# Rotating the queries on VectorE alone, with gains on latents, a one-product centring, another load order and rewritten queues

## The edit

- The rotation of the queries is four VectorE operations; GpSimd's two are gone, and with them its stages.
- The diagonal matrix, its product and the copy of its result are gone. The gains (two columns, times the score scale) are applied when ScalarE copies the turned latents out of PSUM, in two activations instead of one copy, and when VectorE forms the remainder.
- For the centring of the feed-forward weights, VectorE first adds the two halves of the weights, and TensorE makes one product of the sum instead of two that accumulate, into the other score bank.
- The first rotary load goes ahead of the first query and key weights, and the output weights are loaded in two halves.
- The queues of the four engines are in a new order (the beginnings of two and all of the third are shown; ScalarE's is left out).

```diff
     "tensor": """
         fill.0.6 fill.0.8 fill.0.13 fill.0.15 fill.0.24 fill.0.2 fill.0.18 fill.0.19 fill.0.11 turn_x_f.0.0
-        fill.0.25 turn_x_f.1.0 route_f.0.0 route_f.1.0 gains.0.0 base_f.0.0 center.0.0 turn_h_f.0.0 base_f.1.0
-        turn_h_f.1.0 lora_f.0.0 lora_f.1.0 absorb.0.0 turn_x_q.0.0 absorb.1.0 turn_x_q.1.0 qkv.0.0 qkv.1.0
+        fill.0.25 turn_x_f.1.0 route_f.0.0 route_f.1.0 base_f.0.0 base_f.1.0 turn_h_f.0.0 center.0.0
+        turn_h_f.1.0 lora_f.0.0 lora_f.1.0 turn_x_q.0.0 absorb.0.0 absorb.1.0 turn_x_q.1.0 qkv.0.0 qkv.1.0
         latents.0.0 center.0.1 latents.1.0 chunk.0.0 absorb.0.1 absorb.1.1 chunk.1.0 absorb.0.2 absorb.1.2
-        keys.0.0 chunk.0.1 turn_q.0.0 absorb.0.3 absorb.1.3 turn_q.1.0 chunk.0.2 scores.0.0 keys.1.0 chunk.0.3
-        turn_q.0.1 chunk.1.1 wvo.0.0 turn_q.0.2 turn_p.0.0 scores.0.1 turn_q.0.3 scores.0.2 chunk.1.2 scores.0.3
-        turn_q.1.1 scores.1.0 chunk.1.3 scores.1.1 turn_p.0.1 wvo.0.1 values.0.0 values.0.1 wvo.0.2 turn_p.0.2
-        scores.1.2 turn_q.1.2 scores.1.3 turn_p.0.3 wvo.0.3 values.0.2 values.0.3 turn_p.1.0 scores.1.4
-        project.0.0 scores.1.5 turn_q.1.3 turn_p.1.1 project.0.1 turn_p.1.2 scores.1.6 turn_x_b.0.0 turn_p.1.3
...
+        keys.0.0 chunk.0.1 turn_q.0.0 absorb.0.3 absorb.1.3 turn_q.1.0 chunk.0.2 scores.0.0 turn_q.0.1 chunk.0.3
+        turn_q.0.2 scores.0.1 keys.1.0 chunk.1.1 scores.0.2 turn_q.0.3 chunk.1.2 scores.0.3 turn_q.1.1
+        scores.1.0 chunk.1.3 scores.1.1 turn_p.0.0 wvo.0.0 values.0.0 wvo.0.1 turn_p.0.1 scores.1.2 scores.1.3
+        turn_p.0.2 turn_q.1.2 values.0.1 wvo.0.2 wvo.0.3 turn_p.0.3 turn_q.1.3 scores.1.4 scores.1.5 turn_p.1.0
+        values.0.2 values.0.3 turn_p.1.1 project.0.0 scores.1.6 turn_p.1.2 project.0.1 turn_p.1.3 values.1.0
...
     """,
     "vector": """
-        norm_f.0.0 norm_f.0.1 norm_f.1.0 shift_f.0.0 norm_f.1.1 shift_f.1.0 gains.0.0 gate_f.0.0 gate_f.0.1
+        norm_f.0.0 norm_f.0.1 norm_f.1.0 norm_f.1.1 shift_f.0.0 gains.0.0 shift_f.1.0 gate_f.0.0 gate_f.0.1
         gate_f.0.2 gate_f.1.0 gate_f.0.3 gate_f.1.1 gate_f.0.4 gate_f.0.5 gate_f.1.2 gate_f.0.6 gate_f.1.3
-        gate_f.1.4 gate_f.1.5 gate_f.1.6 center.0.0 add_f.0.0 norm_q.0.0 norm_q.0.1 add_f.1.0 norm_q.1.0
-        norm_q.1.1 raw.0.0 absorb.0.0 raw.1.0 latents.0.0 center.0.1 latents.1.0 key_rotary.0.0 key_rotary.1.0
-        rotate.0.0 keys.0.0 absorb.0.1 keys.1.0 rotate.1.0 absorb.0.2 absorb.0.3 keys_low.0.0 rotate.0.1
-        scores.0.0 turn_q.1.0 rotate.0.2 invert.0.0 scale_p.0.0 rotate.0.3 keys_low.1.0 scores.0.1 rotate.1.1
-        scores.0.2 invert.0.1 scores.0.3 invert.0.2 scale_p.0.1 scale_p.0.2 rotate.1.2 wvo.0.0 scores.1.0
-        turn_q.1.1 scores.1.1 invert.0.3 scale_p.0.3 invert.1.0 scale_p.1.0 o.0.0 wvo.0.1 rotate.1.3 wvo.0.2
-        scores.1.2 turn_q.1.2 invert.1.1 wvo.0.3 scale_p.1.1 scores.1.3 invert.1.2 o.0.1 scale_p.1.2 invert.1.3
...
+        gate_f.1.4 gate_f.1.5 gate_f.1.6 add_f.0.0 add_f.1.0 center.0.0 norm_q.0.0 norm_q.0.1 absorb.0.0 raw.0.0
+        norm_q.1.0 pair.0.0 raw.1.0 latents.0.0 key_rotary.0.0 norm_q.1.1 latents.1.0 keys.0.0 key_rotary.1.0
+        rotate.0.0 absorb.0.1 center.0.1 rotate.1.0 absorb.0.2 rotate.0.1 absorb.0.3 turn_q.1.0 rotate.0.2
+        scores.0.0 keys.1.0 rotate.0.3 keys_low.0.0 scores.0.1 rotate.1.1 scores.0.2 invert.0.0 keys_low.1.0
+        scale_p.0.0 scores.0.3 invert.0.1 scale_p.0.1 rotate.1.2 turn_q.1.1 scores.1.0 rotate.1.3 invert.0.2
+        scores.1.1 invert.0.3 scale_p.0.2 scale_p.0.3 wvo.0.0 scores.1.2 wvo.0.1 turn_q.1.2 scores.1.3
+        invert.1.0 scale_p.1.0 invert.1.1 scale_p.1.1 o.0.0 wvo.0.2 wvo.0.3 turn_q.1.3 scores.1.4 scores.1.5
...
         gate_b.1.6 add_b.0.0 add_b.1.0
     """,
     "gpsimd": """
-        norm_f.0.0 norm_f.1.0 norm_q.0.0 rotary_w.0.0 norm_q.1.0 rotary_w.0.1 rms.0.0 rms.1.0 rotate.0.0
-        rotate.1.0 rotary_w.0.2 rotary_w.0.3 rotate.0.1 rotate.0.2 rotate.0.3 rotate.1.1 rotate.1.2 rotate.1.3
-        norm_b.0.0 norm_b.1.0
+        norm_f.0.0 norm_f.1.0 rotary_w.0.0 norm_q.0.0 rms.0.0 norm_q.1.0 rms.1.0 rotary_w.0.1 rotary_w.0.2
+        rotary_w.0.3 norm_b.0.0 norm_b.1.0
     """,
...
             load(qkv_wt[:], qkv_w, qkv_w_loaded)
+            load(rotary_raw[:, :, 0:4], rotary_in[:, :, 0:4], rotary_loaded[0])
             load(qb_nope[:, 0:4], qb_nope_in[:, 0:4], qb_nope_loaded[0])
             load(wk_raw[:], wk, wk_loaded)
-            load(rotary_raw[:, :, 0:4], rotary_in[:, :, 0:4], rotary_loaded[0])
             load(rotary_raw[:, :, 4:8], rotary_in[:, :, 4:8], rotary_loaded[1])
             load(consts[:, C_MASK:C_ALL], consts_in[:, C_MASK:C_ALL], tables_loaded)
             load(qb_nope[:, 4:8], qb_nope_in[:, 4:8], qb_nope_loaded[1])
             load(qb_nope[:, 8:16], qb_nope_in[:, 8:16], qb_nope_loaded[2])
             load(rotary_raw[:, :, 8:16], rotary_in[:, :, 8:16], rotary_loaded[2])
             load(wv_raw[:], wv, wv_loaded)
-            load(wo_t[:], wo_t_in, wo_loaded)
+            load(wo_t[:, 0:8], wo_t_in[:, 0:8], wo_loaded[0])
+            load(wo_t[:, 8:16], wo_t_in[:, 8:16], wo_loaded[1])
...
-            def rotate(t, c):
-                n = SEQ.index((t, c))
-                pool.wait_ge(tables_loaded, 16)
-                pool.wait_ge(chunk_out, n + 1)
-                nc.gpsimd.tensor_tensor(qr1[:, n % 2], qnat[:, n % QBUF, :, KL:KD],
-                                        cos_t[:, t, :].unsqueeze(1).broadcast_to([P, HG, DR]), ALU.mult).then_inc(qr1_ready, 1)
-                pool.wait_ge(qr1_ready, n + 1)
-                pool.wait_ge(qr2_ready, n + 1)
-                nc.gpsimd.tensor_tensor(qnat[:, n % QBUF, :, KL:KD], qr1[:, n % 2], qr2[:, n % 2], ALU.add).then_inc(rot_ready, 1)
-
...
-            def query_gains():
-                act.wait_ge(gqs_psum, 1)
-                nc.scalar.copy(gqs[:], score_ps[0][:, 0:2 * P]).then_inc(gqs_ready, 1)
-
...
             def latents(t):
                 act.wait_ge(latents_psum, t + 1)
-                nc.scalar.copy(qlT[:, :, tile_cols(t)], side_ps["f"][t][:, 0:2 * P].rearrange("p (k s) -> p k s", k=2))\
-                    .then_inc(latents_hi, 1)
+                act.wait_ge(gq_ready, 1)
+                for part in range(2):
+                    nc.scalar.activation(qlT[:, part, tile_cols(t)], side_ps["f"][t][:, part * P:(part + 1) * P], ACT.Copy,
+                                         scale=gq[:, part:part + 1]).then_inc(latents_hi, 1)
 
...
             def query_gains():
 
                 dve.wait_ge(gains_loaded, 16)
-                dve.wait_ge(ident_loaded, 16)
-                nc.vector.tensor_scalar(gdiag[:, 0:P], ident, gains[:, G_Q:G_Q + 1], -SCORE_SCALE, ALU.mult, ALU.mult)
-                nc.vector.tensor_scalar(gdiag[:, P:2 * P].rearrange("p (n c) -> p n c", n=2),
-                                        ident[:, 0:QT].unsqueeze(1).broadcast_to([P, 2, QT]), gains[:, G_Q + 1:G_ALL], -SCORE_SCALE, ALU.mult, ALU.mult)\
-                    .then_inc(gdiag_ready, 1)
+                nc.vector.tensor_scalar(gq[:], gains[:, G_Q:G_ALL], -SCORE_SCALE, None, ALU.mult).then_inc(gq_ready, 1)
+
+            def pair_sum():
+
+                dve.wait_ge(route_w_loaded, 16)
+                dve.wait_ge(base_w_loaded, 16)
+                nc.vector.tensor_tensor(fw_pair[:], fw[:, 0, :], fw[:, 1, :], ALU.add).then_inc(pair_ready, 1)
 
             def center(i):
 
...
                     nc.vector.scalar_tensor_tensor(qkv_wt[:], score_ps[0][:, 0:QKV].unsqueeze(1).broadcast_to([P, KH, QKV]), -1.0 / H,
                                                    qkv_wt[:], ALU.mult, ALU.add).then_inc(centered, 1)
                     return
-                nc.vector.scalar_tensor_tensor(fw_b[:], score_ps[0][:, 0:FW].unsqueeze(1).broadcast_to([P, KH, FW]), 1.0 / H,
+                nc.vector.scalar_tensor_tensor(fw_b[:], score_ps[1][:, 0:FW].unsqueeze(1).broadcast_to([P, KH, FW]), 1.0 / H,
                                                fw[:], ALU.mult, ALU.subtract).then_inc(centered, 1)
 
...
             def latents_raw(t):
                 bank = sum_ps["f"][t]
                 dve.wait_ge(qkv_ready, t + 1)
-                dve.wait_ge(gqs_ready, 1)
-                nc.vector.tensor_tensor(raw[:, t, 0:P], bank[:, 0:P], gqs[:, 0:P], ALU.mult)
-                nc.vector.tensor_tensor(raw[:, t, P:2 * P].rearrange("p (n c) -> p n c", n=2),
-                                        bank[:, P:QL].unsqueeze(1).broadcast_to([P, 2, QT]),
-                                        gqs[:, P:2 * P].rearrange("p (n c) -> p n c", n=2), ALU.mult).then_inc(raw_ready, 1)
+                nc.vector.tensor_copy(raw[:, t, 0:P], bank[:, 0:P])
+                nc.vector.tensor_copy(raw[:, t, P:2 * P].rearrange("p (n c) -> p n c", n=2),
+                                      bank[:, P:QL].unsqueeze(1).broadcast_to([P, 2, QT])).then_inc(raw_ready, 1)
 
...
             def latents_low(t):
                 bank = side_ps["f"][t]
-                dve.wait_ge(latents_hi, t + 1)
```

(102 more changed lines are left out.)

## The computation

```python
def _layernorm(x, axis=-1, eps=1e-05): return (x - mean(x)) / sqrt(var(x) + eps)

def attn(hidden_states, ...):      # H, NH, QLORA, KVLORA, DN, DR, DV = 256, 16, 192, 64, 128, 64, 128
    q_a = hidden_states @ w_qa.T
    q = rmsnorm(q_a, g_qa) @ w_qb.T                      # 16 heads of 128 + 64
    q_nope, q_pe = (q[..., :DN], q[..., DN:])
    ckv = hidden_states @ w_kva.T
    compressed_kv, k_pe = (ckv[..., :KVLORA], ckv[..., KVLORA:])
    kv = rmsnorm(compressed_kv, g_kva) @ w_kvb.T
    k_nope, v = (kv[..., :DN], kv[..., DN:])
    q_pe = q_pe * cos + rotate_half(q_pe) * sin
    k_pe = k_pe * cos + rotate_half(k_pe) * sin
    scores = einsum([q_nope, q_pe], [k_nope, k_pe]) * (DN + DR) ** (-0.5)
    attn = softmax(where(tril, scores, min))
    return (attn @ v) @ w_o.T

def ffn(x, base_W, router_W, A, B, biases):              # R, RP, K = 64, 2, 8
    logits = repeat(sigmoid(x @ router_W.T), RP) + biases
    sparse = keep the top K of logits, else 0
    gating = sparse / sum(sparse) * K
    return x @ base_W.T + (16.0 / K) * ((x @ A.T) * gating @ B.T)

x = x + 0.5 * ffn(_layernorm(x))
x = x + attn(_layernorm(x))
x = x + 0.5 * ffn(_layernorm(x))
```

## Baseline

| what | before |
|---|---|
| measured | 80.52 us (80.52 to 80.96) |
| span of the profiled execution, slowest core | 78.1 us |
| spans of the 8 cores | 76.1 to 78.1 us, mean granted clock 0.991 to 1.000 |
| PE / DVE / ACT / POOL busy | 71.5 / 52.1 / 47.0 / 26.4 us |
| TensorE busy in the six stretches of ten us from 10 to 70 us | 9.98, 9.80, 9.66, 10.00, 10.00, 9.55 us |
| TensorE's largest waits between 9 and 61 us | 0.44 us for qkv_wt, 0.34 us for qT_lo, 0.2 us "issue" |
| VectorE busy in 40:50 and 50:60 us | 9.48 and 9.29 us |
| one rotation on GpSimd, each of two operations (128x256) | 806 and 733 ns |
| VectorE's operation on 128x256 (L682) | 420 ns, one every 0.34 us |
| issues of wk_raw and of the first rotary_raw | at 4.03 and 4.54 us |
| query and key products (L838) | 15.48 to 17.64 us on the chain that ended last |

### Its profile

How to read it: one execution, slowest core, us unless ns; L and a number is a source line. 1 busy time by engine, 2 the same in 40 slices (tenths; PEclk the granted TensorE clock), 3 DMA queues, 4 the chain that set the end, 5 groups by cost and what they waited for, 6 DMA issues and landing times.

```text
span 78.1 us, 1858 instructions; the slowest of 8 cores (76.1 to 78.1 us)
## 1 busy us (share of the span) xinstructions
PE 71.5 (91%) x610; PEld 59.1 (76%) x610; DVE 52.1 (67%) x228; ACT 47.0 (60%) x140; POOL 26.4 (34%) x52
## 2 busy tenths in 40 slices
PE   4999899999999899899999999999999999978930
PEld 4987665867778787659898779799988997948610
DVE  0091896658999066372858999999969669653830
ACT  6103411565657755885999999995988685512010
POOL 5045000599767977517330305300005200004000
PEclk9999999999999999999999999999999999999999
DMA  1779987999999820000000000000000000000011
GB/s 22 208 138 278 280 193 134 301 312 334 274 342 375 369 117 17 0 4 0 0 4 0 8 0 0 0 4 8 0 0 0 0 0 0 8 0 0 0 67 67
DMA packets 3321, 7.56 MB, mean 97 GB/s; under 512 B 560, under 2 KB 1904, under 8 KB 3184
## 3 DMA queue, kind: packets, MB, share of 16 engines
q1 hardware_dynamic: 3088, 7.31, 31.2%
q10 hardware_dynamic: 224, 0.13, 0.7%
HBM read 7.18 MB, written 0.26 MB: 95 GB/s over the span
## 4 chain that ended last, share of the span: by engine, by line
PE 72%; DMA 9%; DVE 5%; issue 4%; ACT 3%; SPq 3%; ACTq 0%
PE bank L766 15%; PE bank L930 11%; PE bank L900 9%; DMA qkv_wt<-in_qkv_w 9%; PE bank L961 7%; PE bank L866 6%; PE bank L881 5%; PE bank L976 4%; PE bank L805 3%; PE bank L785 3%; PE bank L815 3%; PE bank L838 3%; SPq L292 3%; PE bank L979 2%; ACT qb_nope L459 1%
## 5 line engine op out<-in xcount | busy, mean ns | idle before, releaser
L459 ACT ACTIVATE qb_nope<-qb_nope,low 128x128 f32<-128x128 f32 (+1 forms) x32 | 14.3, 449 | 0.3 <-DVE low L682 0.2
L682 DVE CUSTOM_DVE_ANT_0 qb_nope<-bank,consts 128x128 f32<-128x128 f32 (+1 forms) x32 | 9.8, 354 | 3.5 <-issue 3.5
L364 POOL TENSOR_TENSOR qnat<-qr 128x256 f32<-128x256 f32 x8 | 5.9, 733 | 9.3 <-DVE qr L671 9.3
L468 ACT COPY probT<-bank 128x512 f32<-128x512 f32 x12 | 7.1, 593 | 2.3 <-PE bank L766 2.1
L697 DVE TENSOR_TENSOR qb_nope<-qb_nope,inv 128x512 f32<-128x512 f32 x12 | 8.0, 684 | 0.1
L360 POOL TENSOR_TENSOR qr<-qnat,consts 128x256 f32<-128x256 f32 x8 | 6.4, 806 | 4.7 <-ACT qnat L442 4.7
L766 PE MATMUL bank<-consts,qb_nope 128*128 128x128 f32 x48 | 7.4, 277 | 0.2 <-DVE qb_nope L697 0.2
L442 ACT ACTIVATE qnat<-bank,rms 128x512 f32<-128x512 f32 x8 | 5.5, 686 | 3.0 <-PE bank L900 3.0
L331 POOL TENSOR_SCALAR b_var<-b_mv 128x1 f32<-128x1 f32 x2 | 0.8, 424 | 18.6 <-DVE b_mv L555 18.6
L900 PE MATMUL bank<-wq_hi,qlT 128*128 128x512 f32 x16 | 6.9, 433 | 0.0
L961 PE MATMUL bank<-probT,kc 128*64 128x128 f32 x96 | 6.3, 277 | 0.0
(11 more groups left out here) (150 smaller groups left out, 179.8 us busy)
## 6 DMA issues: line engine op xcount, KB each, us to landing
wo_t<-in_wo_t SPq DMA_DIRECT2D x1, 2048.0 KB, 18.1
qb_nope<-in_qb_nope SPq DMA_DIRECT2D x2, 384.0 KB, 9.5
qb_nope<-in_qb_nope SPq DMA_DIRECT2D x1, 768.0 KB, 11.8
wk_raw<-in_wk SPq DMA_DIRECT2D x1, 512.0 KB, 9.2
rotary_raw<-in_rotary SPq DMA_DIRECT2D x2, 256.0 KB, 9.8
rotary_raw<-in_rotary SPq DMA_DIRECT2D x1, 512.0 KB, 13.0
wv_raw<-in_wv SPq DMA_DIRECT2D x1, 512.0 KB, 13.8
qkv_wt<-in_qkv_w SPq DMA_DIRECT2D x1, 320.0 KB, 7.0
```

Of the source, the lines that this page charges most:

```text
L364: nc.gpsimd.tensor_tensor(qnat[:, n % QBUF, :, KL:KD], qr1[:, n % 2], qr2[:, n % 2], ALU.add).then_inc(rot_ready, 1)
L459: last = nc.scalar.activation(prob[:, n % BUF, part], neg[:, n % BUF, part], ACT.Exp, scale=-1.0, bias=low[:, t, h:h + 1], accum_out=den[: ...
L468: nc.scalar.copy(probT[:, n % BUF, :], probT_ps[:]).then_inc(probT_ready, 1)
L682: last = nc.vector.tensor_tensor_reduce(neg[:, n % BUF, part], score_ps[n % 2][:, part], mask[:, S - width:S], 1.0, BIG, ALU.add, ALU.min, ...
```

## A guess before measuring

The prediction took TensorE to set the pace over most of the span, so only less matmul work or a shorter head or tail helps. It counted 0.3 us in the chunk stage and 0.1 at the head: 80.52 - 0.4 = 80.1 us, range 78.9 to 81.3.

## On the chip

| | before | after |
|---|---|---|
| measured, median (4 runs each) | 80.63 us (80.52 to 80.96) | 84.97 us (83.58 to 85.44) |
| ratio of undisturbed runs | | 1.043, 95% interval 1.035 to 1.050 |
| profiled execution: time; spans of the cores | spans 76.1 to 78.1 us | 83.58 us; spans 78.1 to 81.6 us |
| PE / DVE / ACT / POOL busy, slowest core | 71.5 / 52.1 / 47.0 / 26.4 us | 70.4 / 60.1 / 47.2 / 14.2 us |

What follows compares the result with a forecast made beforehand.

Steps and rivals of the forecast that it cites:

- TensorE sets the pace, and about 1.4 us of its work and waiting leaves: TensorE, busy 9.55 to 10.0 of every 10 us from 10 to 70 us, loses about 1.4 us, all early.
- its own terms, 0.44, 0.45 and 0.6 us: Early TensorE savings: first centring's wait for weights filled (0.44), gains product gone (0.45), feed-forward centring one product fewer (0.6).
- 0.1 us of it: The gain counted at the head, before the first chunk, in the forecast sum: 0.1 us.
- The key weights land near 14.3 us, and the first chunk starts within 0.2 us of before: Head: key weights land near 14.3 us, not 13.2; TensorE waits; first chunk starts within 0.2 us of 19.0 us.
- a load time (9.8 us): First rotary load, issued at about 4.5 us, takes 9.8 us; its landing time of 14.3 us is given to the key weights.
- Sixteen more VectorE operations at 0.34 us each, 5.5 us, mostly find room before 40 us: VectorE takes 16 operations of 128x256, 5.5 us; free: 4.1 us from 30 to 40 us, 0.5 us from 40 to 50.
- each rotation loses a round trip through GpSimd: Query rotations, put ahead of the crowded 40 to 50 us stretch, each lose a GpSimd round trip; no separate size given.
- The waits of 0.34 and 0.2 us in the chunk stage may close, 0.3 us gained: TensorE's two waits in the chunk stage, 0.34 and 0.2 us, may close; 0.3 us counted as gained.
- The strongest way to slower: Extra VectorE work delays scaled probabilities past TensorE's queue from 40 to 60 us, where VectorE had 1.2 us free: 81.5 us.

## Afterwards

### Why the prediction was wrong

It said 80.1 us in a range of 78.9 to 81.3; the kernel took 84.97 us (median), 1.043 of before (1.035 to 1.050).

**The main cause** is a pair of costs, each shown by taking it away.

1. VectorE's rotations collide with GpSimd. In the changed kernel, three VectorE operations on two SBUF inputs took 1.39, 1.38 and 1.11 us instead of 0.42, 0.28 and 0.28, each while GpSimd formed a rotary remainder (1.28 to 1.56 us), and alike on all eight cores. That is 2.9 us in the one stretch where VectorE set the pace: TensorE then waited 1.27 us for the last absorb remainder, and the way from the first chunk to the first scores grew from 9.4 to 10.0 us to 11.8 us. With GpSimd's last three remainders cut to a quarter (the rest left at zero), and no VectorE instruction touched, they took 0.57, 0.28 and 0.29 us, that way was 9.5 us on five cores, and the kernel took 81.86 us. The Trainium skill, "SBUF — State Buffer", section "Who interferes with whom", states that a VectorE instruction with two SBUF inputs contends with a GpSimd instruction that reads SBUF, and one with at most one SBUF input, outside the 2-port modes, does not; the traces agree on both: a VectorE remainder whose first input is in PSUM ran beside a GpSimd remainder in its usual 0.68 us.
2. The first rotary load ahead of the key weights. These landed at 12.2 to 16.0 us against 11.7 to 13.2 us, and the last core began its first chunk at 21.5 us, not 19.2. With the old order of loads (and of the stages that hang on it) in the changed kernel: 82.45 us. With the new order alone in the kernel before: 83.15 us, 1.028 of before (1.007 to 1.049); there TensorE waited 1.6 to 2.3 us for the key weights on four cores, while the slowest core of the profiled execution was late by a low granted clock instead, so the size of this cost rests on the first of the two runs.

With both taken out of the changed kernel it took 80.48 us, 0.995 of before (0.991 to 1.000). Taken out one at a time they gave back 1.6% and 2.2%, together 4.8%: within their intervals the two add up.

**Point by point.**

- *TensorE sets the pace, and about 1.4 us of its work and waiting leaves* (its own terms, 0.44, 0.45 and 0.6 us, add up to 1.5): the work did leave (70.4 us busy against 71.5), but in the head, where it waits for loads and for chains through the other engines. From the first query and key product to the first chunk it even took 4.01 us at least, against 3.70: ScalarE's copy of the latents is now two activations (0.63 us against 0.37) and VectorE's two remainders take 0.35 us each against 0.29. The prediction kept 0.1 us of it in its sum; nothing was kept.
- *The key weights land near 14.3 us, and the first chunk starts within 0.2 us of before:* this step failed. The first rotary load does hold the key weights up, and the middle landings fit (14.2 and 14.8 us). But the landing was worked out from one core, and from a load time (9.8 us) that is the median of two rotary loads. The time is that of the slowest core, and after the change the landings spread over 3.8 us, against 1.5 before. The first chunk missed on the middle cores too: its median start went from 19.1 to 20.5 us, in part by the longer chain above. The step also left out ScalarE, whose queue now has the rounding of the rotary weights ahead of a low-rank copy that TensorE needs: on two cores TensorE waited 1.4 and 1.6 us for that copy while ScalarE waited 1.8 and 2.1 us for the load.
- *Sixteen more VectorE operations at 0.34 us each, 5.5 us, mostly find room before 40 us, where VectorE had 4.1 us free from 30 to 40 us, and each rotation loses a round trip through GpSimd:* this step failed. The price of an operation was taken from one that reads PSUM, with no neighbour, and the stretch where the rotations would meet GpSimd's remainders, 20 to 32 us, was not looked at. The trace of before had the sign in it: on core 7 one of VectorE's rotation steps, 0.28 us as a rule, had taken 0.63 and one 0.83 us, the latter beside a rotation step of GpSimd:

```profile
23.72 0.85 POOL L360 TENSOR_TENSOR qr<-qnat,consts 128x256 f32<-128x256 f32 x1 [0.48 <-ACT qnat L442]
23.89 0.83 DVE L671 TENSOR_TENSOR qr<-qnat,consts 128x128 f32<-128x128 f32 x1
```

- *The waits of 0.34 and 0.2 us in the chunk stage may close, 0.3 us gained:* they were replaced by one of 1.27 us. But once both costs are out, the first chunk to the end took 57.8 to 58.7 us against 58.4 to 59.1. That fits a gain of some 0.5 us under the loss, but that kernel also leaves out part of GpSimd's work, so the gain isn't shown for the change itself.
- *The strongest way to slower, that VectorE's added work delays the probabilities from 40 to 60 us:* it didn't happen in the changed kernel, where TensorE was busy 10.00 of 10 in both stretches. It does in the old queues: with the rotation moved alone, TensorE was busy 9.61 and 9.62 of 10 there and the kernel took 82.13 us, 1.023 of before. In the new queues the stretch from the second tile's first scores to the end was as long with the rotation on VectorE as on GpSimd (39.4 us), so there the cost is hidden.

What stays open: why the loads land so differently from core to core. No run here separates it from the other cores' traffic. The gains on the latents, the one-product centring and the rest of the new queues were not undone one by one; the kernel with both costs out shows only that together they cost nothing.

### What to carry to other kernels

Before work moves from GpSimd to VectorE, list what GpSimd still does in those microseconds: if it reads large tiles from SBUF, price each VectorE operation with two SBUF inputs as if it had to wait for it, and let the collision decide the order. (Beside GpSimd's 0.70 us operation on 128x2 two VectorE steps kept their 0.28 us.) When loads change places, read the landing of each one on every core, judge by the last core, and look for the engines that will now stand in their queue behind the load that moved. A cost can be hidden or laid open by the order of the queues alone, so undo a part in both kernels before it is called free.
